# Graph convolution on one core: selection matrices of two groups per instruction, a later load of x, and another split of the output stage

**Trace summary.** The page is one execution under the profiler, slowest core; times in us unless marked ns, Lnnn a source line. Parts: engine busy times, 40 slices in busy tenths (PEclk is TensorE's granted clock), DMA queues, the critical chain, the costliest instruction groups (busy, mean ns, idle before and its releaser), DMA issues.

```text
span 650.7 us, 25442 instructions
## 1 busy us (share of the span) xinstructions
PE 624.6 (96%) x10256; PEld 381.9 (59%) x10256; DVE 518.8 (80%) x914; ACT 588.2 (90%) x691; POOL 432.0 (66%) x425
## 2 busy tenths in 40 slices
PE   5998999999999999999999999999999999998991
PEld 4854565555555555565556555555555555555671
DVE  5438888888888888888888888888888888886785
ACT  3357999999999999999999999999999999994564
POOL 3057777777777777777777777777777777772000
PEclk9998999999999999999999999999999999999997
DMA  8695453444444443434344444444343434331022
GB/s 256 251 292 168 117 166 116 129 117 127 129 118 129 116 134 114 129 117 133 113 131 117 130 115 127 124 127 129 113 133 117 129 114 133 115 99 34 25 91 86
DMA packets 40767, 83.92 MB, mean 129 GB/s; under 512 B 8228, under 2 KB 19647, under 8 KB 40743
## 3 DMA queue, kind: packets, MB, share of 16 engines
q0 software_dynamic: 19968, 54.55, 28.1%
q1 hardware_dynamic: 20775, 29.07, 14.6%
HBM read 77.11 MB, written 6.48 MB: 128 GB/s over the span
## 4 chain that ended last, share of the span: by engine, by line
POOL 65%; issue 20%; PE 8%; DMA 2%; DVE 2%; ACT 1%; SPq 1%; POOLq 0%; ACTq 0%; DVEq 0%
POOL msg L332 65%; PE psum L498 3%; PE psum L548 3%; PE psum L679 2%; DMA xT_sb<-in_xT 1%; DMA msg<-h_table,src_sb 1%; DVE stats L972 0%; DVE a L911 0%; DVE z L967 0%; DMA h_table<-h_sb 0%; ACT z L461 0%; PE psum L521 0%; DVE msg L805 0%; ACT e L439 0%; POOLq L75 0%
## 5 line engine op out<-in xcount | busy, mean ns | idle before, releaser
L332 POOL DMA_INDIRECT msg<-h_table,src_sb x416 | 425.6, 1023 | 157.4 <-issue 126.4
L536 PE MATMUL psum<-m_sb,a 128*32 128x256 f32 x6656 | 380.0, 380 | 0.6 <-DVE a L774 0.5
L536 PEld LDWEIGHTS psum<-m_sb,a 128*32 128x32 f32 x6656 | 211.3, 111 | 125.9 <-issue 2.5
L797 DVE SCALAR_TENSOR_TENSOR e<-e,psum 128x1024 f32<-128x1024 f32 (+1 forms) x105 | 127.2, 1211 | 84.9 <-ACT e L377 84.8
L805 DVE TENSOR_TENSOR msg<-e,msg 128x1024 f32<-128x1024 f32 (+1 forms) x105 | 127.0, 1209 | 6.2 <-DMA msg<-h_table,src_sb 6.0
L774 DVE SCALAR_TENSOR_TENSOR a<-e,psum 128x1024 f32<-128x1024 f32 x104 | 126.3, 1214 | 0.7 <-issue 0.7
L521 PE MATMUL psum<-att,m_sb 64*128 64x256 f32 x832 | 117.8, 402 | 3.0 <-DMA att<-in_attrT 3.0
L377 ACT ACTIVATE e<-e,half_one 128x1024 f32<-128x1024 f32 (+1 forms) x105 | 118.7, 1131 | 0.0
L357 ACT ACTIVATE e<-e,half_one 128x1024 f32<-128x1024 f32 x104 | 118.5, 1140 | 0.1
L352 ACT ACTIVATE e<-psum 128x1024 f32<-128x1024 f32 x104 | 106.4, 1023 | 11.2 <-PE psum L521 11.2
L370 ACT ACTIVATE psum<-m_bias 128x1024 f32<-128x1024 f32 x104 | 106.9, 1028 | 10.6 <-PE psum L505 7.7
(11 more groups left out here) (71 smaller groups left out, 232.3 us busy)
## 6 DMA issues: line engine op xcount, KB each, us to landing
att<-in_attrT SPq DMA_DIRECT2D x52, 256.0 KB
msg<-h_table,src_sb POOLq DMA_INDIRECT x416
z<-in_x SPq DMA_DIRECT2D x1, 3200.0 KB, 15.3
h_table<-h_sb SPq DMA_DIRECT2D x12, 256.0 KB, 3.3
out<-z SPq DMA_DIRECT2D x5, 512.0 KB
xT_sb<-in_xT SPq DMA_DIRECT2D x1, 1152.0 KB, 10.4
xT_sb<-in_xT SPq DMA_DIRECT2D x2, 512.0 KB, 6.3
xT_sb<-in_xT SPq DMA_DIRECT2D x1, 1024.0 KB, 8.0
```

The costliest lines, as they stand in the source:

```text
L332: pool.indirect_dma_start(msg[:, g % 4, j * F:(j + 1) * F], None, h1_table, bass.IndirectOffsetOnAxis(src_sb[:, t:t + 1], 0))\
L536: last = nc.tensor.matmul(u2[b][c:c + TWIN, h, j * F:(j + 1) * F], a1[:, b, e0 + c:e0 + c + TWIN], m2_sb[:, kf, :], start=False, stop=(kf ...
L797: nc.vector.scalar_tensor_tensor(out=e, in0=e, scalar=LN_MAX, in1=u2_part(b, half), op0=ALU.min, op1=ALU.max).then_inc(wf_ready, 1)
```

**Timings so far.**

| what | value |
| --- | --- |
| time, median of 3 runs | 654.51 us (652.38 to 655.49) |
| time of the profiled execution | 652.47 us, span 650.7 us |
| TensorE matmul busy | 624.6 us (96%) |
| VectorE busy | 518.8 us (80%) |
| ScalarE busy | 588.2 us (90%) |
| GpSimd busy | 432.0 us (66%) |
| mean granted TensorE clock | 0.992 of full speed |

**Task.**

```python
def _L0_gnn_ref(h, edge_index, edge_weight, edge_attr, ...):      # h: 3125 x 256, 53125 edges, 50 attributes
    h1 = h @ aw_W + aw_b
    C = 0.5 * (jnp.cos(edge_weight * (PI / CUTOFF)) + 1.0)
    Wf = ssp(ssp(edge_attr @ m1_W + m1_b) @ m2_W + m2_b)          # ssp(x) = softplus(x) - log 2
    Wf = Wf * C[:, None]
    src, dst = (edge_index[0], edge_index[1])                     # sorted by dst
    msg = h1[src] * Wf
    agg = jax.ops.segment_sum(msg, dst, num_segments=n_nodes)
    out = ssp(agg @ o1_W + o1_b) @ o2_W + o2_b
    return out
x = _layernorm(x + _L0_gnn_ref(x, ...), axis=-1)
```

**Change tried.** VectorE builds the match, the placement and the weighting of two groups with one instruction each, in every second step, and waits for TensorE's reads of one group later than before (g - 2 in place of g - 3). Nine matmuls of zeros stand ahead of TensorE's first work, and x transposed is loaded in five cuts in place of four. The load of x moves in SyncE's queue from ahead of the attributes of the first iterations to behind them and behind o1_W and o2_W. The bias is added to x for two tiles at a time, in the later half of the loop. The output stage has chunks of 3, 4, 4, 4, 4, 3, 2, 1 tiles in place of 3, 4, 4, 4, 4, 4, 2, and its last two chunks are scaled after the last sum.

```diff
-        XT_CUTS = [0, 512, 1024, 2048, NP]
+        XT_CUTS = [0, 256, 512, 1024, 2048, NP]
...
+        SIZES = [3, 4, 4, 4, 4, 3, 2, 1]
...
-            sp.dma_start(z[:, :, :], x.rearrange("(t p) f -> p t f", p=P)).then_inc(x_loaded, 16)
-
             def attributes(q, k):
...
             sp.dma_start(o1_sb[:, :, :], o1_W.rearrange("(k p) f -> p k f", p=P)).then_inc(o_loaded, 16)
             sp.dma_start(o2_sb[:, :, :], o2_W.rearrange("(k p) f -> p k f", p=P)).then_inc(o_loaded, 16)
+            sp.dma_start(z[:, :, :], x.rearrange("(t p) f -> p t f", p=P)).then_inc(x_loaded, 16)
...
+            pe.wait_ge(zeros_ready, 1)
+            for _ in range(9):
+                nc.tensor.matmul(psum[:, 0, :], zeros_bf[:, 0:P], zeros_bf[:, :], start=True, stop=True)
             pe.wait_ge(aw_loaded, 16)
...
+            def match_two(g, k):
+
+                if positive(g - 2):
+                    dve.wait_ge(msg_read, g - 2)
+                nc.vector.tensor_tensor(own_sel[:, k:k + 2, :, :].rearrange("p g j n -> p (g j) n"),
+                                        iota[:, 0:TWIN].unsqueeze(1).to_broadcast([P, 2 * TILES, TWIN]),
+                                        rel[:, bass.ds(g * TILES, 2 * TILES)].unsqueeze(2)
+                                        .to_broadcast([P, 2 * TILES, TWIN]), ALU.is_equal).then_inc(match_done, 2)
+
+            def place_two(g, k):
+                if positive(g - 2):
+                    dve.wait_ge(win_done, g - 2)
+                nc.vector.tensor_tensor(place[:, k:k + 2, :], iota[:, :].unsqueeze(1).to_broadcast([P, 2, WIN]),
+                                        tile_off[:, bass.ds(g, 2)].unsqueeze(2).to_broadcast([P, 2, WIN]),
+                                        ALU.is_equal).then_inc(place_ready, 2)
+
+            def weigh_two(g, k):
+                dve.wait_ge(match_done, g + 2)
+                sels = own_sel[:, k:k + 2, :, :].rearrange("p g j n -> p (g j) n")
+                nc.vector.tensor_tensor(sels, sels, cut[:, bass.ds(g * TILES, 2 * TILES)].unsqueeze(2)
+                                        .to_broadcast([P, 2 * TILES, TWIN]), ALU.mult).then_inc(sel_ready, 2)
...
-                if mid and fits:
-                    match_own(s - 1, (k - 1) % UNROLL)
-                    place_own(s - 1, (k - 1) % UNROLL)
-                    weigh_own(s - 1, (k - 1) % UNROLL)
+                if mid and fits and k % 2:
+                    match_two(s - 1, k - 1)
+                    place_two(s - 1, k - 1)
+                    weigh_two(s - 1, k - 1)
...
-                if fits and edge and s == NG - 1:
-                    match_own(s, k)
-                    place_own(s, k)
-                    weigh_own(s, k)
...
             def outputs(early):
                 steps[0] = 0
-                for c in range(CHUNKS + 2):
...
+                for c in range(CHUNKS):
+                    if c > 0 or not early:
                         o_clamp(c)
                     if c >= 2:
                         o_scale(c - 2)
+                    if c > 0 or not early:
                         o_act(c)
...
+                    if c >= 1:
                         o_sum(c - 1)
+                o_sum(CHUNKS - 1)
+                for c in (CHUNKS - 2, CHUNKS - 1):
+                    o_scale(c)
```

More of the change, by code:

```diff
@@ L71, in gnn_resnorm_kernel @@
     H1_BEFORE_M1 = 8
-    CHUNKS = (NTILES + TILES - 1) // TILES
-    assert KF == 2 and NG % UNROLL == 0 and NG // UNROLL - 1 == NTILES and N + WIN <= NP + WIN and NWIN * WIN == NP
+    CHUNKS = 8
+    assert KF == 2 and NG % UNROLL == 0 and NG // UNROLL - 2 > NTILES // 2 and N + WIN <= NP + WIN and NWIN * WIN == NP
     with ExitStack() as ctx:
@@ L163, in gnn_resnorm_kernel @@
         o_loaded = sem("o_loaded")
-        XT_CUTS = [0, 512, 1024, 2048, NP]
-        xT_loaded = [sem(f"xT_loaded{i}") for i in range(4)]
+        XT_CUTS = [0, 256, 512, 1024, 2048, NP]
+        xT_loaded = [sem(f"xT_loaded{i}") for i in range(5)]
         x_loaded = sem("x_loaded")
@@ L170, in gnn_resnorm_kernel @@
         m1_filled = sem("m1_filled")
+        zeros_ready = sem("zeros_ready")
         m2_bias_ready = sem("m2_bias_ready")
@@ L224, in gnn_resnorm_kernel @@
         block = ctx.enter_context(nc.Block())
-        rest = NTILES - TILES * (CHUNKS - 2)
+        SIZES = [3, 4, 4, 4, 4, 3, 2, 1]
+        assert sum(SIZES) == NTILES
         def first_tile(c):
-            return 0 if c == 0 else (rest + 1) // 2 + TILES * (c - 1)
+            return sum(SIZES[:c])
         def chunk_tiles(c):
-            return (rest + 1) // 2 if c == 0 else rest // 2 if c == CHUNKS - 1 else TILES
+            return SIZES[c]
         EARLY = P * first_tile(2)
@@ L255, in _ @@
             xT_v = xT.rearrange("(k p) n -> p k n", p=P)
-            for i in range(4):
+            for i in range(5):
                 a, b = XT_CUTS[i], XT_CUTS[i + 1]
                 sp.dma_start(xT_sb[:, :, a:b], xT_v[:, :, a:b]).then_inc(xT_loaded[i], 16)
-                if i == 0:
+                if i == 1:
                     sp.dma_start(dst_g[:, :], dst_groups).then_inc(dst_loaded, 16)
@@ L267, in _ @@
                     sp.dma_start(o1_bias[:, :], o1_b).then_inc(bias_loaded, 16)
-                if i == 1:
+                if i == 2:
                     sp.wait_ge(m1_filled, 1)
@@ L467, in outputs @@
                 act.wait_ge(bias_loaded, 64)
-                for c in range(CHUNKS + 2):
-                    if c < CHUNKS:
-                        o_exp(c)
+                for c in range(CHUNKS):
+                    o_exp(c)
                     if c >= 2:
                         o_rstd(c - 2)
-                    if c < CHUNKS:
-                        o_ln(c)
+                    o_ln(c)
                     if c >= 2:
                         o_norm(c - 2)
+                for c in (CHUNKS - 2, CHUNKS - 1):
+                    o_rstd(c)
+                for c in (CHUNKS - 2, CHUNKS - 1):
+                    o_norm(c)
             with act.If(widest_span < WIN):
@@ L713, in link @@
                 dve.wait_ge(setup_step, done[0])
+            nc.vector.memset(zeros_bf[:, :], 0.0).then_inc(zeros_ready, 1)
             nc.vector.memset(m1_sb[:, :], -LN2).then_inc(m1_filled, 1)
@@ L717, in _ @@
             nc.vector.memset(half_one[:, :], 0.5)
-            nc.vector.memset(zeros_bf[:, :], 0.0)
             dve.wait_ge(dst_loaded, 16)
@@ L841, in add_own, with residual @@
                 add_window(sums, start, agg_added)
-            def residual(t):
+            def residual(t, n):
                 dve.wait_ge(x_loaded, 16)
-                nc.vector.tensor_tensor(z[:, bass.ds(t, 1), :], z[:, bass.ds(t, 1), :], o2_bias[:, :].unsqueeze(1),
-                                        ALU.add).then_inc(xb_ready, 1)
+                nc.vector.tensor_tensor(z[:, bass.ds(t, n), :], z[:, bass.ds(t, n), :],
+                                        o2_bias[:, :].unsqueeze(1).to_broadcast([P, n, F]), ALU.add).then_inc(xb_ready, n)
             def add_all(g, k):
@@ L941, in edges @@
                     step(s, s, fits, 0)
-                with dve.Fori(1, NG // UNROLL - 1) as q:
+                pairs = NG // UNROLL - 1 - NTILES // 2
+                with dve.Fori(1, pairs) as q:
                     for k in range(UNROLL):
                         step(q * UNROLL + k, k, fits, q)
-                    residual(q - 1)
-                residual(NTILES - 1)
+                with dve.Fori(pairs, NG // UNROLL - 1) as q:
+                    for k in range(UNROLL):
+                        step(q * UNROLL + k, k, fits, q)
+                    residual((q - pairs) * 2, 2)
+                if NTILES % 2:
+                    residual(NTILES - 1, 1)
                 starts = []
@@ L992, in outputs @@
                 steps[0] = 0
-                for c in range(CHUNKS + 2):
-                    if c < CHUNKS and (c > 0 or not early):
+                for c in range(CHUNKS):
+                    if c > 0 or not early:
                         o_clamp(c)
@@ L1001, in outputs @@
                         dve.wait_ge(xb_ready, NTILES)
-                    if 1 <= c <= CHUNKS:
+                    if c >= 1:
                         o_sum(c - 1)
+                o_sum(CHUNKS - 1)
+                for c in (CHUNKS - 2, CHUNKS - 1):
+                    o_scale(c)
             with dve.If(widest_span < WIN):
```

**Outcome.** New time over old: 1.0050, so close to no change.

The kernel became slower: 656.71 us (median of 7 runs, 655.22 to 657.70) against 653.88 us for the kernel before in the same comparison, a ratio of 1.0050 with an interval of 1.0031 to 1.0069. The profiled execution took 657.21 us, with a span of 655.3 us (before 652.47 and 650.7).

What follows compares the result with a forecast made beforehand. TensorE, without a gap at 5.31 us a group, was taken to bound the loop's middle, with gains only at the ends and through GpSimd. Sum: 654.5 - 3.5 (x's load) - 1.0 (selections) = 650.0 us, range 646.0 to 653.0.

Steps and rivals of the forecast that it cites:

- the new head: At the start, matmuls of zeros and finer first cut end in the same wait for x transposed's next cut: nothing.
- The gain from moving the load of x: Early loop: TensorE's attribute wait and slow second layer go, 4.6 us; GpSimd passes on 2.5 to 4.5 us.
- the 4.6 us of the sum: Early loop: 3.0 us of TensorE's wait for attributes plus 1.6 us of slower second layer, both to go.
- the 1 us for selections: Loop's end: the last group's selections come earlier, no longer beside its last gather, about 1 us less.
- the one stretched gather of each group: GpSimd in the loop: one gather per group held until VectorE's selections are over, 1.27 us in place of 0.95.
- The danger of the late load: Strongest opposing case: x's load delays gathered rows and stops TensorE as long; with longer selections and extra chunk, 655.5 us.
- the steady pace: Middle of the loop: TensorE works without a gap, 5.31 us a group; shorter VectorE selection work takes nothing off.
- the output stage: At the end: the split shortens the last chunk but adds small VectorE work; end moves half a microsecond either way.

**Why the prediction was wrong.**

It forecast 650.0 us, 4.5 us faster; the kernel took 656.71 us, 2.8 us slower than the one before.

**The main cause is the new head, which the prediction had put at nothing.** It said that the matmuls of zeros and the finer first cut of x transposed "end in the same wait for the next cut", so that neither moves the end. But the second cut went into the load queue ahead of the destinations. These reached VectorE at 8.07 us in place of 6.63, the matmuls that spread the window starts came late, TensorE stood idle for 2.51 us ahead of them, and its granted clock fell to 0.50 for the stretch from 12 to 16 us. The 48 node matmuls that follow took 12.60 us in place of 10.63, and started 0.75 us later. With the old four cuts put back alone, the destinations behind the first of them again, and the zeros, the late load of x, the selections and the output split kept, the kernel took 654.26 us, 1.0005 times the one before (0.9989 to 1.0022). With the zeros alone taken out it took 654.05 us, 1.0000 times (0.9979 to 1.0021), so it takes the cuts and the zeros together to lose the 2.8 us. How much each does to the head isn't settled: without the zeros the granted clock still fell (0.78 and 0.79 in place of 0.50 and 0.69), and the first layer started 2.0 us later than before the change, in place of 2.7. The delay passes on because the head lies ahead of both chains that can end the loop: TensorE's steps and GpSimd's gathers, whose first one moved from 38.13 to 40.66 us. Of the 6.7 us between forecast and measurement the head makes 2.5 (656.71 - 654.26), as the run with the old cuts parts them; the other 4.3 (654.26 - 650.0) are the gain that did not arrive.

**The gain from moving the load of x was real early on, and could not arrive.** The early steps became 4.0 us shorter, close to the 4.6 us of the sum. The prediction let GpSimd pass on 2.5 to 4.5 us of it; that term is zero, and so is the 1 us for selections that no longer lie beside the last gather. The gathers took 552.0 us from first to last, before as after, and 551.7 to 553.6 in the six kernels tried; they end when they began plus that, and moving x doesn't start them earlier. In the trace of the kernel before, the last messages already waited 1.52 us for their rows, and a TensorE that is earlier waits longer: with x loaded in seven pieces its last first-layer matmuls started at 579.11 us in place of 585.10, the last messages then waited 3.90 us, the clock fell to 0.66 behind that wait, and the time stayed at 656.90 us. The reverse shows it from the other side: with 2.56 us of work put ahead of the gathers of the kernel before, the first gather came 1.6 us later and the kernel became 1.0 us slower (ratio 1.0019, 1.0006 to 1.0031). The old head together with x in seven pieces was not run.

**What holds the gathers was named wrongly.** The prediction put the one stretched gather of each group (1.27 us in place of 0.95) down to VectorE's selections, and expected 1 us from having none beside the last gather. In the changed kernel gathers are stretched as much in the steps without selections (1.24 us for the one at 309.84 us). They start while the message multiply runs (two inputs from SBUF, 1.22 us), and end 0.81 to 0.83 us behind its end, for 102 of 104 groups in both kernels. The multiplies come once in each of TensorE's steps of 5.31 us, and the change leaves them as they were, so GpSimd's pace stayed. The Trainium skill, page "SBUF — State Buffer", section "SBUF: two separate sides", tells of one port pair that VectorE and GpSimd share as an exclusive lock: whichever starts first has it for its whole instruction, and a VectorE instruction with two SBUF inputs takes part in this only against a GpSimd instruction that reads SBUF. A gather takes its row numbers from SBUF, and the traces agree in one direction, with the 0.81 to 0.83 us behind the multiply as their mark of it. The other direction doesn't show: 203 of the 206 whole multiplies of both kernels began while a gather was under way, and took 1.22 to 1.23 us, as the other three did. The box in that section on blocked descriptors names only VectorE's two-port modes; here a plain multiply with two inputs, at 1.22 us for 1024 elements, holds the gathers, and the measurement decides. No run changed the multiply itself, so the hold is read from the rows alone.

**The danger of the late load was seen, and it is in the trace.** Issued at 91.77 us, the 3.2 MB crowd the gathers, VectorE waits 5.93 us for rows, and TensorE loses 7.0 us in two steps, the lower clock included (5.57 us for a second layer that takes 3.64). That is more than the 4.0 us won. It sets the end in the profiled execution of the changed kernel, where the last messages start at 597.65 us, 2 us past the time that the gathers alone would give (40.66 + 552.0 + 2.9 = 595.6 us). In the traces, the old cuts alone bring the last store from 650.15 to 647.51 us, 2.6 of the 4.0 us by which it came later than before the change (646.15); the rest stays, with the break of 7 us. In the medians the break hardly shows: with x loaded ahead of the loop again the kernel took 656.50 us, though the head of that profiled execution was also 1 us later. How the 2.8 us of the medians divide between the two chains is not settled; that the head is needed for them is, since with the old cuts the break is still there and the time is that of the kernel before.

**Right were** the steady pace (5.31 us a step before and after, with 17.6 us less work on VectorE), and the output stage: from the last tile sums to the issue of the last store it takes 50.36 us in place of 50.99. With head and x's load as before, and only selections, bias and output split changed, the kernel took 653.67 us, 1.0004 times the one before (0.9993 to 1.0015).

**What to carry to other kernels.**

Follow each chain that must end, from its own start: a gather engine that is a little late at the end, and paced by the loop, ends later by about what its start moves, and an engine that gets ahead of it only waits. A transfer put ahead in a load queue moves all behind it; look for what waits on those, and for the idle time that it makes on an engine whose clock can fall. A large load moved off one wait should be checked against the transfers that it then runs beside.

**What the runs showed of the hardware.**

An indirect gather of 128 rows takes 0.95 us of GpSimd, and starts 1.25 us behind the one before it; if it starts while VectorE multiplies two SBUF tiles, it ends 0.81 to 0.83 us behind the end of that multiply. This held for 102 gathers in the kernel before and 102 after, and none that started inside a message multiply was spared there. In the other kernels there are a few exceptions: two gathers that began within 0.04 us of the start of a multiply took 0.95 us, and those multiplies 1.28 and 1.29 us.

In the four kernels with the five cuts of x transposed, TensorE was idle for 1.56 to 2.51 us ahead of the matmuls that spread the window starts, and its granted clock was 0.50 to 0.79 in the two stretches from 12 to 20 us. In the four with the old cuts it was idle there for at most 0.31 us, and the clock stayed 1.00, with the matmuls of zeros or without, although up to 2.16 us of idle time followed those 12 matmuls.

A load of 3.2 MB beside the gathers of the loop took 19.0 us to land (15.3 us at its old place), and rows that otherwise are there in time came 5.93 us late.
